# Attention scores with the keys' high and low parts side by side in one matmul

### Which function is being tuned?

```python
def _L0_attn_ref(x, Wq, bq, Wk, bk, Wv, bv, Wo, bo):
    scale = 1.0 / np.sqrt(dh).astype(np.float32)
    q = (x @ Wq + bq).reshape(b, h, t, dh)
    k = (x @ Wk + bk).reshape(b, t, h, dh).transpose(0, 2, 3, 1)
    v = (x @ Wv + bv).reshape(b, t, h, dh).transpose(0, 2, 1, 3)
    logits = jnp.einsum('bhtd,bhds->bhts', q, k) * scale
    mask = jnp.triu(jnp.full((t, t), -jnp.inf, dtype=x.dtype), k=1)
    weights = jax.nn.softmax(logits + mask, axis=-1)
    out = jnp.einsum('bhts,bhsd->bhtd', weights, v)
    out = out.transpose(0, 2, 1, 3).reshape(b, t, h * dh)
    return out @ Wo + bo

x = x + 0.5 * _L0_ffn_ref(_layernorm(x, axis=-1), ...)
x = x + _L0_attn_ref(_layernorm(x, axis=-1), ...)
x = x + 0.5 * _L0_ffn_ref(_layernorm(x, axis=-1), ...)
```

### Which lines change?

The high and low parts of the keys lie in one buffer, and the first query tile's high part is multiplied with both by one matmul of 256 columns, whose halves land side by side. Its low part is multiplied with the keys' high part as before; the second query tile keeps three matmuls, at another place in the bank. VectorE adds the half that came from the low keys to the triangular mask, into a buffer of its own, for both sequences; then it takes the four maxima, the first tile's with that sum in the mask's place. A semaphore orders the sums before the maxima.

```diff
--- before.py
+++ after.py
@@ -1037,7 +1037,9 @@
         Q = Split(ctx, nc, tag + "q", [P, NW, 2, HG * S])
         QS = 2
         QF = sb("q_full", [P, QS, CHUNK])
-        K = Split(ctx, nc, tag + "k", [P, CHUNK])
+        KK = sb("k", [P, 2, CHUNK], F32R)
+        K_hi, K_lo = KK[:, 0, :], KK[:, 1, :]
+        LOWM = sb("low_masked", [P, 2, P])
         PR = sb("weights", [P, 2, 2, 3 * P])
         PT = Split(ctx, nc, tag + "weightsT", [P, 2, 3 * P])
         O = Split(ctx, nc, tag + "headT", [P, 2, CHUNK])
@@ -1056,6 +1058,7 @@
         s_bo = sem("bo_added")
         s_xv = sem("xv_in")
         s_sc = sem("scores")
+        s_lm = sem("low_masked")
         s_nm = sem("neg_max")
         s_exp = sem("exp")
         s_rs = sem("rsum")
@@ -1291,7 +1294,7 @@
 
             def keys(m, b, h):
                 hold(act, s_pr, m + 1)
-                nc.scalar.activation(K.hi[:], bank(b), ACT.Identity, bias=BIAS[:, 1, bass.ds(h, 1)]).then_inc(s_pr_hi, 1)
+                nc.scalar.activation(K_hi, bank(b), ACT.Identity, bias=BIAS[:, 1, bass.ds(h, 1)]).then_inc(s_pr_hi, 1)
 
             def queries(d):
                 for r in range(NQ):
@@ -1376,9 +1379,14 @@
                     dve.wait_ge(s_pt, 2 * n - 2)
                 hold(dve, s_sc, n + 1)
                 for b in range(2):
-                    for t, cols in enumerate((slice(0, P), slice(P, 3 * P))):
+                    nc.vector.tensor_tensor(LOWM[:, b, :], bank(SB[b])[:, P:2 * P], C.causal[:, P:2 * P], ALU.add
+                                            ).then_inc(s_lm, 1)
+                for b in range(2):
+                    hold(dve, s_lm, 2 * n + b + 1)
+                    for t in range(2):
+                        mask = C.causal[:] if t else LOWM[:, b, :]
                         nc.vector.tensor_tensor_reduce(
-                            out=PR[:, u, b, cols], in0=bank(SB[b], 3 * P)[:, cols], in1=C.causal[:, (1 - t) * P:2 * P],
+                            out=PR[:, u, b, t * P:(2 * t + 1) * P], in0=bank(SB[b])[:, 2 * t * P:(3 * t + 1) * P], in1=mask,
                             scale=-SCALE, scalar=-MASKED, op0=ALU.add, op1=ALU.min,
                             accum_out=NM[:, u, b, t:t + 1]).then_inc(s_nm, 1)
 
@@ -1430,7 +1438,7 @@
                 nc.vector.tensor_tensor(x, x, ps[:, YB * CHUNK:(YB + 2) * CHUNK], ALU.add).then_inc(s_ya, 1)
 
             def keys(m, b, h):
-                biased_lo(m, K.lo[:], b, BIAS[:, 1, bass.ds(h, 1)], K.hi[:])
+                biased_lo(m, K_lo, b, BIAS[:, 1, bass.ds(h, 1)], K_hi)
 
             def round(d, first, last):
                 for s in range(SL):
@@ -1483,11 +1491,12 @@
                     pe.wait_ge(s_nm, 4 * n)
                 for b in range(2):
                     q = lambda t: pair(Q, slice(None), w, b, slice(j * S + t * P, j * S + (t + 1) * P))
-                    k = lambda t: pair(K, slice(None), slice(b * S, b * S + (t + 1) * P))
-                    for t in range(2):
-                        at = SB[b] * CHUNK + t * P
-
-                        ins = matmul3(nc, ps[:, at:at + (t + 1) * P], q(t), k(t), t == 0, t == 1, skip_group_check=True)
+                    both = KK[:, :, b * S:b * S + P]
+                    q_hi, q_lo = q(0)
+                    nc.tensor.matmul(bank(SB[b])[:, 0:2 * P], q_hi, both, start=True, stop=False, skip_group_check=True)
+                    nc.tensor.matmul(bank(SB[b])[:, 0:P], q_lo, both[:, 0, :], start=False, stop=False, skip_group_check=True)
+                    k = KK[:, 0, b * S:(b + 1) * S], KK[:, 1, b * S:(b + 1) * S]
+                    ins = matmul3(nc, bank(SB[b])[:, 2 * P:4 * P], q(1), k, False, True, skip_group_check=True)
                 ins.then_inc(s_sc, 1)
 
             def keys(m, b, j, p):
```

### What did one profiled run look like?

One profiled execution on the slowest core, in us unless ns is written; L12 is line 12 of the kernel. 1 busy time (PEld: TensorE's weight loads), 2 busy tenths in 40 slices (PEclk: granted clock), 3 DMA queues, 4 the chain that ended last, 5 costly groups with the idle time before them and its releaser, 6 DMA issues. The chain is left out here.

```text
span 1074.6 us, 21831 instructions
## 1 busy us (share of the span) xinstructions
PE 983.5 (92%) x6737; PEld 900.6 (84%) x6737; DVE 685.3 (64%) x1865; ACT 590.8 (55%) x1465; POOL 380.7 (35%) x407
## 2 busy tenths in 40 slices
PE   5998999946999999999999999999999689799996
PEld 4877998836899999999999999899999578799885
DVE  7854553778666666676676666666766596455456
ACT  4344674233765765666666657656666343466531
POOL 4672234735621241211233112412111247432275
PEclk9998999978999999999999999999999899899998
DMA  9424662353110121011111101100110222356434
GB/s 305 134 100 132 192 170 84 93 153 96 42 41 1 41 74 57 8 39 39 59 39 39 39 0 39 59 31 8 39 40 1 56 66 98 107 175 185 123 88 148
DMA packets 84467, 87.07 MB, mean 81 GB/s; under 512 B 15632, under 2 KB 70080, under 8 KB 84416
## 3 DMA queue, kind: packets, MB, share of 16 engines
q1 hardware_dynamic: 67776, 59.17, 17.9%
q0 software_dynamic: 6144, 16.79, 4.9%
q10 hardware_dynamic: 10496, 10.49, 2.8%
HBM read 43.43 MB, written 26.21 MB: 65 GB/s over the span
## 5 line engine op out<-in xcount | busy, mean ns | idle before, releaser
L1204 POOL TENSOR_SCALAR at_weights<-at_weights,at_rsum 128x128 f32<-128x128 f32 (+1 forms) x128 | 96.7, 766 | 429.6 <-DVE at_rsum L1387 429.6
L1282 ACT ACTIVATE at_weights<-at_weights,at_neg_max 128x128 f32<-128x128 f32 (+1 forms) x256 | 113.7, 451 | 1.5 <-DVE at_neg_max L1380 1.5
L1391 DVE SCALAR_TENSOR_TENSOR at_headT_lo<-ps,at_bias,at_headT_hi 128x512 fp32r<-128x512 f32 x64 | 48.1, 751 | 87.1 <-ACT at_headT_hi L1305 87.1
L362 ACT ACTIVATE f_silu<-ps 128x512 f32<-128x512 f32 (+1 forms) x48 | 28.8, 599 | 116.3 <-PE ps L43 116.3
L41 PE MATMUL ps<-at_xT_hi,at_wq_hi 128*128 (+1 forms) x256 | 75.3, 294 | 12.9 <-DVE at_k_lo L1391 7.2
L527 POOL DMA_INDIRECT f_gathered<-expert_out,f_gather_ix_all x64 | 72.4, 1131 | 36.3 <-issue 18.3
L1277 ACT ACTIVATE at_weightsT_hi<-ps 128x384 fp32r<-128x384 f32 x128 | 55.9, 490 | 45.3 <-PE ps L1559 45.2
L1380 DVE CUSTOM_DVE_ANT_0 at_weights<-ps,causal 128x128 f32<-128x128 f32 (+1 forms) x256 | 76.1, 354 | 2.6 <-PE ps L43 2.3
L1299 ACT ACTIVATE at_q_hi<-at_q_full 128x512 fp32r<-128x512 f32 x64 | 43.1, 674 | 58.2 <-DVE at_q_full L1400 58.2
L1391 DVE SCALAR_TENSOR_TENSOR at_k_lo<-ps,at_bias,at_k_hi 128x512 fp32r<-128x512 f32 x64 | 48.1, 751 | 42.1 <-ACT at_k_hi L1294 42.1
L41 PE MATMUL ps<-at_k_hi,at_q_hi 128*128 128x128 f32 (+1 forms) x256 | 73.8, 288 | 0.9 <-DVE at_q_lo L59 0.9
(11 more groups left out here) (194 smaller groups left out, 3564.9 us busy)
## 6 DMA issues: line engine op xcount, KB each, us to landing
f_ex_rows<-expert_in SPq DMA_DIRECT2D x16, 640.0 KB, 4.4
expert_out<-f_ex_out ACTq DMA_DIRECT2D x16, 640.0 KB, 4.6
at_xT_pair_hi<-at_xT_hi SPq DMA_DIRECT2D x16, 512.0 KB, 3.1
at_xT_pair_lo<-at_xT_lo SPq DMA_DIRECT2D x16, 512.0 KB, 3.8
expert_in<-zeros SPq DMA_DIRECT2D x2, 2560.0 KB, 15.5
f_raw_wu<-in_L_ffn_w_up_gate SPq DMA_DIRECT2D x32, 128.0 KB, 3.2
f_raw_up<-n_L_ffn_shared_w_up_gate SPq DMA_DIRECT2D x8, 320.0 KB, 4.0
x<-in_L_attn_x SPq DMA_DIRECT2D x4, 512.0 KB, 5.6
```

The lines of the kernel that those rows point to most:

```text
L1204: nc.gpsimd.tensor_scalar(PR[:, u, 0, cols], PR[:, u, 0, cols], RS[:, u, 0, t:t + 1], None, ALU.mult).then_inc(s_norm[0], 1)
L1282: nc.scalar.activation(PR[:, u, b, cols], PR[:, u, b, cols], ACT.Exp, bias=NM[:, u, b, t:t + 1], scale=-1.0, accum_out=SUM[:, b, t:t + 1]) ...
L1391: nc.vector.scalar_tensor_tensor(out=lo, in0=bank(b), scalar=bias, in1=hi.bitcast(F32), op0=ALU.add, op1=ALU.subtract).then_inc(s_pr_lo, 1)
```

### How fast was the old version?

| | before |
|---|---|
| median of 3 runs | 1075.17 us (1073.84 to 1076.18) |
| profiled execution: own time, span | 1076.35 us, 1074.6 us |
| mean granted TensorE clock | 0.969 |
| busy: PE / weight loads / DVE / ACT / POOL | 983.5 / 900.6 / 685.3 / 590.8 / 380.7 us |
| PE matmuls, DVE instructions | 6737, 1865 |

### What was predicted before the run?

TensorE was taken to limit the attention stage (busy 98.96 of 100 us). Of at most 14.7 us saved on scores, 11 were taken as gain, giving 1064 us, between 1059 and 1072 us.

### What happened to the run time?

Faster: a run takes 0.65% less time than it did.

The changed kernel takes 1068.57 us (median of 4 runs, 1066.88 to 1071.18) against 1075.38 us before (also of 4): 0.9935 of the time, 95% interval 0.9917 to 0.9953. The profiled execution was the slowest of the four, 1071.18 us, with a span of 1069.4 us and a mean granted clock of 0.963.

The account below looks back on a forecast made before the run.

Parts of the forecast that it names:

- TensorE pays for each matmul and not for each column: Attention scores: six matmuls of a batch take 0.69 us, about 0.115 us each at 128 or 256 columns; five need 0.575.
- the scores would save 0.23 us a step, at most 14.7 us: Score matmuls: one fewer removes 0.115 us per batch, 0.23 us per step, at most 14.7 us in 64 steps.
- The price of VectorE's two additions: VectorE, ahead of the maxima: two 128x128 additions take 0.42 to 0.56 us and a little for the wait.
- The additions just fit: VectorE before the head's matmuls: 0.87 us of room, 0.64 us once scores are 0.23 us shorter, holds the additions.
- the loss would lie in the plain steps: ScalarE, plain steps: its head copy starts with no idle recorded before it, so later exponentials may give back some tenths.
- 11 of 14.7 us would be kept: Whole kernel: 11 of the at most 14.7 us saved on scores taken as gain, giving 1064 us; 0.82 faster.
- The strongest way to the other side: 32 plain steps: additions and wait cost 1.05 us, 0.18 us over the room; about 1081 us; slower given 0.10.

### Why the time lay in the predicted range, and which step was wrong

The main cause of the measured gain: TensorE limits the attention stage (98.96 of 100 us busy before, 98.81 after, at the full granted clock, 1.00), its score matmuls cost about 0.115 us each on average, whether 128 or 256 columns wide, and the change issues ten for the scores of a step instead of twelve. The scores fell by 0.21 us a step, 13.4 us if all 64 steps do as in the middle rounds. With these matmuls and without VectorE's additions the kernel took 1064.34 us, 11.6 us less than before by the ratio of the runs; the whole change, by the same measure, took off 7.0 us. More than half of what is missing from 13.4 (about 3.7 of 6.4 us) was lost to the additions, mostly in the steps of the first head of each group of four (j = 0), and about 2 us to output matmuls that ran slower. The prediction had set aside the same 3.7 us (11 of 14.7 kept), but for another cause in other steps: that these agree, and with it part of how near the time came, is luck.

- That TensorE pays for each matmul and not for each column: right. Before and after stream the same 1,152 columns for a sequence; twelve matmuls took 1.38 us and ten took 1.17 in the same kind of step. Each is preceded by a weight load of its own (6737 loads for 6737 matmuls before, 6609 for 6609 after). (The Trainium skill, TensorE: Matmul & The Clock Gate, section Back-to-back issue gap, says that the spacing of matmuls in a stream is set by the load and the matmul together. The trace fits that, with a load ahead of each matmul and 0.115 to 0.117 us for one in these two blocks, but no run here separates the two.)
- That the scores would save 0.23 us a step, at most 14.7 us: slightly too much. Six matmuls took 0.69 us but five take 0.585, not 0.575; the step saves 0.21 us, 64 steps 13.4.
- The price of VectorE's two additions, 0.42 to 0.56 us and a little for the wait: right. The first maximum starts 0.43 us after the first addition, wait included.
- "The additions just fit", between VectorE's maxima and the head product (the head) that needs the low part of the transposed weights (the low weights): this is the step that failed. The room, from the end of the low weights to the head, was read as 0.87 us in a plain step (third or fourth head), where four tiles of output matmuls run ahead of the head. At j = 0 only three do, and the room was 0.53 us in one such step (low weights done at 594.40, head at 594.93). That the shorter scores take from the room was right, as VectorE comes to the scores no sooner: with the new matmuls and no additions 0.34 us were left, less than the 0.43 of the additions. With the whole change TensorE then waited 0.15 us, and lost another 0.10 as its second matmul came 0.22 us after the first instead of 0.12. In the other j = 0 step of a round the room was 0.62 us; with the change 0.13 were left, so that there the additions did just fit, and yet the second matmul came after 0.22 us. So the j = 0 steps gained next to nothing (9.33 to 9.38 us, 9.47 to 9.43).
- That the loss would lie in the plain steps, by later exponentials on ScalarE: wrong place and wrong cause. Steps of the third and fourth head kept 0.15 to 0.18 us, and what they lack to 0.21 is about what their output matmuls lost (0.05 to 0.06). Taking the low weights between the two sequences' maxima, at j = 0 alone, brought the j = 0 steps to 9.14 and 9.28 us, which shows that the low weights' lateness held them.
- That 11 of 14.7 us would be kept, 1064 us: too much; the measured 1068.57 us lies inside 1059 to 1072, and faster was right. Per round of eight steps: 8 x 0.21 = 1.68 us gained; about 0.25 lost to slower output matmuls (three times 0.05 to 0.06, twice 0.04, with or without the additions); 0.46 lost to the additions (72.91 against 72.45 us), about 0.35 at j = 0, the rest in the last step. That leaves 0.97, and 1.01 was measured (73.92 to 72.91) in the six middle rounds, which would be 8.1 us in eight. In the profiled executions the first round gained only 0.1 us, and the attention steps together 7.3. The end-to-end gain is 7.0 us with an interval of 5.1 to 8.9 (0.9917 to 0.9953 of 1075 us).
- The strongest way to the other side, additions that overrun the room in the plain steps and make the kernel slower (1081 us, with 1.05 us for them where 0.43 was measured): the mechanism was real, but in the j = 0 steps, which that sum left out, and only as large as the gain there. With the additions alone, behind the old matmuls, the kernel took 1078.4 us, 1.001 of before: they overran almost nothing while the scores were long.

### What carries over to other kernels?

Room for new work must be read in every kind of step, at the narrowest, and after taking off what the same change saves on the engine that waits: a faster limiting engine moves its own deadlines forward. Short matmuls are counted, not measured in columns, when their spacing does not change with width (here 128 against 256 columns; the 512-column matmuls of the values start 0.23 us apart). When work has to be added to an engine off the limit, see what on its list the limiting engine needs next, and put that first.

### What did the runs show of the hardware that was not expected?

The spacing of the 256-column output matmuls went from 0.113 us (12 in 1.36 us) to 0.118 us (12 in 1.42) in the plain steps, at the same granted clock (1.00) and with nothing changed in them. It came in all three kernels with the new score matmuls and not with the additions alone; in the j = 1 steps it was 0.118 us before and after. What sets it is open. It costs about 0.25 us a round, 2 us in all.

A wait that barely holds TensorE cost more than its length here: 0.15 us of waiting for the low weights came with 0.10 us more between the first two matmuls behind it. In the first step of a round, where the head came only 0.02 us later behind the last output matmul (0.14 us against 0.12 without the additions), the same 0.10 us was lost.
